# A four-layer graph network on one core: later loads held back at the seams between stages, two blocks without drain, result copies moved ahead of the activations

### What is the reference?

```python
edge_index = jnp.stack([src, dst])
h = relu(layernorm(x)); x = x + gin(h, edge_index, ...)      # segment_sum(h[src], dst), 512 -> 1024 -> 512 with batch norms
h = relu(layernorm(x)); x = x + gcn_two_layers(h, ...)       # twice: segment_sum(norm * (h @ W)[src], dst) + b
h = relu(layernorm(x)); x = x + paths(h, edge_attr, ...)     # 64 products of 32-wide segments per edge, summed at dst
h = relu(layernorm(x)); x = x + edge_mlp(h, edge_attr, ...)  # segment means in both directions, three products, PReLU
```

### What does the change do?

In `sum_segments` the copies of group g now stand between the root and the activations of group g+1, and the `ends` rows of a group go in one transfer in place of four. `add_cut_rows` no longer waits for the accumulating transfer: the wait stands ahead of the first gather, and the load of group 1 waits for it too; in `gcn` the load of group 2 waits for the first group's gathers. In `path_products`, `sum_messages` and `last_layer` the loads of edge attributes, nodes and sides wait for the first gathers or accumulations. The blocks of `path_products` and `sum_messages` end without the drain of GpSimd.

```diff
--- before.py
+++ after.py
@@ -799,7 +799,6 @@
 
     nc.gpsimd.indirect_dma_start(out=t.seg_in, out_offset=bass.IndirectOffsetOnAxis(ap=t.cut_dest[0][:, 0:1], axis=0),
                                  in_=t.cut_sum[:], in_offset=None, compute_op=ALU.add).then_inc(landed, 16)
-    pl.wait_ge(landed, 16)
 
 
 def make_cut_sum(nc, ctx, q, ends, name, psum):
@@ -932,29 +931,38 @@
                     norm_credit_scalar(a, norm)
                     a.sem_inc(relued, TILE_CREDIT)
 
-                def prepare(g, par, i):
+                def widen(g, par, i):
                     a.wait_ge(summed, tiles_two_before(g))
                     if first:
                         a.wait_ge(index.same_made, g + 1)
                     nc.scalar.copy(same[:, par], t.same[q][:, DS(g * GT, GT), :]).then_inc(widened, 1)
                     if normed:
                         norm_root(nc, a, norm, t, g, par, GT)
+
+                def bend(g, par, i):
+                    if normed:
                         a.wait_ge(norm.ready, group_done(g))
                         a.wait_ge(summed, tiles_two_before(g))
                         for k in range(GT):
                             nc.scalar.activation(z[:, par, k, :], x[:, g % SLOTS, k, :], ACT.Relu, bias=norm.shift[:, par, k:k + 1],
                                                  scale=norm.scale[:, par, k:k + 1]).then_inc(relued, 1)
 
+                def start(g, par, i):
+                    widen(g, par, i)
+                    bend(g, par, i)
+
                 def body(g, par, i, nxt):
                     if nxt:
-                        prepare(*nxt)
+                        widen(*nxt)
                     wait_uses(a, stored[par], 16 * i)
-                    wait_uses(a, kept[par], 16 * GT * i)
+                    wait_uses(a, kept[par], 16 * i)
                     for k in range(GT):
                         a.wait_ge(summed, tile_done(g, k))
                         nc.scalar.copy(out[:, par, k, :], psum[(GT * g + k) % banks][:]).then_inc(copied, 1)
-
-                edge_groups(a, prepare, body)
+                    if nxt:
+                        bend(*nxt)
+
+                edge_groups(a, start, body)
                 a.wait_ge(cut_added, 1)
                 nc.scalar.copy(t.cut_sum[:], psum[0][0:ET, :]).then_inc(cut_ready, 1)
 
@@ -982,7 +990,7 @@
 
                 edge_groups(pe, start, body)
                 for par in range(2):
-                    pe.wait_ge(kept[par], 16 * GT * (EG // 2))
+                    pe.wait_ge(kept[par], 16 * (EG // 2))
                 pe.wait_ge(copied, tile_done(EG - 1, GT - 1))
                 if first:
                     pe.wait_ge(index.cut_same_made, 1)
@@ -991,9 +999,8 @@
             @block.sync
             def _(sp):
                 def store(g, par, i, nxt):
-                    for k in range(GT):
-                        sp.wait_ge(copied, tile_done(g, k))
-                        sp.dma_start(ends[g * GT + k:g * GT + k + 1, :], out[P - 1:P, par, k, :]).then_inc(kept[par], 16)
+                    sp.wait_ge(copied, tile_done(g, GT - 1))
+                    sp.dma_start(ends[g * GT:(g + 1) * GT, :], out[P - 1:P, par]).then_inc(kept[par], 16)
                     sp.dma_start(table[DS(g * GR, GR), :].rearrange("(k p) d -> p k d", p=P), out[:, par]).then_inc(stored[par], 16)
                     if g == 2:
                         sp.dma_start(raw, weights).then_inc(w_loaded, 16)
@@ -1059,6 +1066,8 @@
             @block.sync
             def _(sp):
                 def load(g, par, i, slot, lap, tail):
+                    if isinstance(g, int) and g == 1:
+                        sp.wait_ge(cut_landed, 16)
                     wait_uses(sp, x_stored[par], 16 * i)
                     load_group(sp, xin[:, par], x, g, tail, loaded[par])
                     if isinstance(g, int) and g == 0:
@@ -1094,6 +1103,8 @@
                     nc.gpsimd.tensor_copy(index[:, par, 0:tiles], t.last[0][:, DS(g * GT, tiles)]).then_inc(indexed, 1)
                     pl.wait_ge(indexed, g + 1)
                     pl.sem_inc(sent, 1)
+                    if isinstance(g, int) and g == 0:
+                        pl.wait_ge(cut_landed, 16)
                     for k in range(tiles):
                         nc.gpsimd.indirect_dma_start(out=agg[:, par, k, :], out_offset=None, in_=t.seg_in,
                                                      in_offset=bass.IndirectOffsetOnAxis(ap=index[:, par, k:k + 1], axis=0)).then_inc(gathered[par], 16)
@@ -1770,6 +1781,10 @@
             @block.sync
             def _(sp):
                 def load(g, par, i, slot, lap, tail):
+                    if isinstance(g, int) and g == 1:
+                        sp.wait_ge(cut_landed, 16)
+                    if isinstance(g, int) and g == 2:
+                        sp.wait_ge(gathered[0], 64)
                     wait_uses(sp, used, tiles_four_before(g))
                     load_group(sp, xin[:, slot], rows, g, tail, loaded[slot])
                     if residual is not None:
@@ -1964,18 +1981,21 @@
 
             return o[:, 2 * n:2 * n + 2].rearrange("p s t k -> p (s t k)")
 
-        with nc.Block() as block:
+        with nc.Block(no_gpsimd_drain=True) as block:
             @block.sync
             def _(sp):
+                sp.dma_start(ids[:].rearrange("o a b -> o (a b)"), paths.rearrange("(o a) b -> o (a b)", o=1)).then_inc(consts, 16)
                 sp.dma_start(coef[:], coeffs.rearrange("(o d) -> o d", o=1).to_broadcast([P, PATHS])).then_inc(consts, 16)
-                sp.dma_start(ids[:].rearrange("o a b -> o (a b)"), paths.rearrange("(o a) b -> o (a b)", o=1)).then_inc(consts, 16)
 
                 def load_attr(batch):
                     if batch >= 2:
                         sp.wait_ge(multiplied, PATHS * (batch - 1))
                     sp.dma_start(attr[:, batch % 2], t.attr_sorted[batch * BT * P:(batch + 1) * BT * P, :].rearrange("(k p) d -> p k d", p=P)).then_inc(attr_loaded[batch % 2], 16)
 
+                sp.wait_ge(gathered[1], GT * 16)
                 load_attr(0)
+                for g in range(2, EG):
+                    sp.wait_ge(gathered[g], GT * 16)
                 load_attr(1)
                 for view, whole in raw:
                     sp.dma_start(view[:], whole).then_inc(raw_loaded, 16)
@@ -2344,6 +2364,7 @@
                     sp.dma_start(attr[:, i % SLOTS], t.attr_sorted[i * GR:(i + 1) * GR, :].rearrange("(k p) d -> p k d", p=P)).then_inc(attr_loaded[i % SLOTS], 16)
 
                 for i in range(SLOTS):
+                    sp.wait_ge(x_got[min(i, 1)], GT * 16)
                     load_attr(i)
                 for i in range(EG):
                     wait_copied(sp, 2 * i, GT - 1)
@@ -2401,8 +2422,12 @@
                     load_group(sp, x[:, j], rows, j, False, loaded[j])
                     if j == 0:
                         sp.dma_start(rest[:], slope.rearrange("(o d) -> o d", o=1).to_broadcast([P, 1])).then_inc(consts, 16)
-                sp.wait_ge(summed, 16 * (GT + 1))
-                for j in range(4):
+                    if j == 1:
+                        sp.wait_ge(summed, 32)
+                    if j == 2:
+                        sp.wait_ge(summed, 16 * (GT + 1))
+                        load_side(0, 0, False)
+                for j in range(1, 4):
                     load_side(j, j, False)
                 with sp.Fori(1, TURNS - 1) as turn:
                     for j in range(4):
```

### What does the profiler show before the change?

One profiled execution on the slowest core, in us unless ns is written; L12 is line 12 of the kernel. 1 busy time (PEld: TensorE's weight loads), 2 busy tenths in 40 slices (PEclk: granted clock), 3 DMA queues, 4 the chain that ended last, 5 costly groups with the idle time before them and its releaser, 6 DMA issues. The chain is left out here.

```text
span 2955.9 us, 38326 instructions
## 1 busy us (share of the span) xinstructions
PE 2506.4 (85%) x11495; PEld 1968.5 (67%) x11495; DVE 1883.8 (64%) x4253; ACT 1151.9 (39%) x1921; POOL 988.5 (33%) x964
## 2 busy tenths in 40 slices
PE   6768999998999996444999749997799399996998
PEld 3327888887888886431777517785567288884887
DVE  7556666665645455344888507775887366655887
ACT  2264444444434333345455421111322244433554
POOL 0232111104754003133332243222522457652444
PEclk8779999999999998567999889998899699998999
DMA  3277666665989866987677397996634568766774
GB/s 122 95 268 250 218 218 224 217 227 184 339 320 393 300 222 251 413 298 279 219 232 229 130 333 270 306 312 235 206 71 76 137 145 182 166 107 209 243 246 160
DMA packets 272519, 669.02 MB, mean 226 GB/s; under 512 B 32924, under 2 KB 36195, under 8 KB 259174
## 3 DMA queue, kind: packets, MB, share of 16 engines
q1 hardware_dynamic: 165786, 366.12, 34.5%
q0 software_dynamic: 65792, 178.28, 23.5%
q10 hardware_dynamic: 40800, 122.89, 10.8%
HBM read 382.56 MB, written 284.39 MB: 226 GB/s over the span
## 5 line engine op out<-in xcount | busy, mean ns | idle before, releaser
L154 PE MATMUL gcn_rps<-gcn_wh,gcn_al 128*128 128x512 f32 x632 | 250.4, 396 | 10.6 <-DVE gcn_al L1825 10.6
L154 PE MATMUL up_yps<-up_ah,up_wl 128*128 128x512 f32 (+1 forms) x640 | 247.7, 387 | 1.4 <-DVE up_al L1138 1.4
L154 PE MATMUL down_ps<-down_zh,pool_low 128*128 128x512 f32 (+1 forms) x640 | 246.8, 386 | 2.2 <-DVE down_zl L1584 2.2
L155 PE MATMUL down_ps<-down_zl,pool_high 128*128 128x512 f32 (+1 forms) x640 | 246.6, 385 | 0.0
L156 PE MATMUL down_ps<-down_zh,pool_high 128*128 128x512 f32 (+1 forms) x640 | 246.4, 385 | 0.0
L156 PE MATMUL gcn_rps<-gcn_wh,gcn_ah 128*128 128x512 f32 x632 | 246.4, 390 | 0.0
L155 PE MATMUL gcn_rps<-gcn_wl,gcn_ah 128*128 128x512 f32 x632 | 246.2, 389 | 0.0
L156 PE MATMUL up_yps<-up_ah,up_wh 128*128 128x512 f32 (+1 forms) x640 | 246.0, 384 | 0.0
L155 PE MATMUL up_yps<-up_al,up_wh 128*128 128x512 f32 (+1 forms) x640 | 245.7, 384 | 0.0
L1875 ACT CAST gcn_ah<-gcn_tps 128x512 fp32r<-128x512 f32 x158 | 84.1, 596 | 287.5 <-PE gcn_tps L1908 287.2
L1577 DVE CAST down_zh<-pool_z 128x512 fp32r<-128x512 f32 (+1 forms) x160 | 70.5, 443 | 186.2 <-PE down_ps L156 176.7
(11 more groups left out here) (412 smaller groups left out, 6346.7 us busy)
## 6 DMA issues: line engine op xcount, KB each, us to landing
y<-up_y ACTq DMA_DIRECT2D x38, 1024.0 KB, 4.1
pool_z<-y SPq DMA_DIRECT2D x19, 2048.0 KB, 11.3
sides<-down_const SPq DMA_DIRECT2D x20, 1024.0 KB, 13.0
seg_a<-gcnseg_out SPq DMA_DIRECT2D x20, 1024.0 KB, 6.0
up_x<-in_x SPq DMA_DIRECT2D x19, 1024.0 KB, 5.4
x<-up_x SPq DMA_DIRECT2D x19, 1024.0 KB, 4.4
y<-down_y ACTq DMA_DIRECT2D x19, 1024.0 KB, 5.4
pool_z<-y SPq DMA_DIRECT2D x19, 1024.0 KB
```

The source lines that it names most:

```text
L154: nc.tensor.matmul(out, wl, ah, start=first, stop=False)
L155: nc.tensor.matmul(out, wh, al, start=False, stop=False)
```

### What were the times without the change?

| | before |
|---|---|
| median of 3 runs | 2962.17 us |
| profiled execution | 2958.03 us, its span 2955.9 us |
| TensorE (PE) busy | 2506.4 us, 85% |
| VectorE (DVE) busy | 1883.8 us, 64% |
| ScalarE (ACT) busy | 1151.9 us, 39% |
| GpSimd (POOL) busy | 988.5 us, 33% |
| granted TensorE clock, 1380 to 1400 us | 0.50 |
| PE busy, 1360 to 1380, 1380 to 1400, 1400 to 1420 us | 11.23, 1.89, 10.71 us |
| PE busy, 2300 to 2320, 2320 to 2340 us | 3.39, 0.00 us |
| ACT in one group of the segment stage of `gcn0` | cast 0.63, root 0.31, activations 2.93, copies 2.01 us |

### What was predicted before the run?

TensorE was taken as busy throughout most stages, so gains lie where it idles, in segment stages and seams. Terms 5 + 3 + 7 + 15 + 2 + 5 + 3 = 40 us; 37 off 2962 gives 2925 us, range 2906 to 2946.

### What happened to the run time?

New time over old: 0.9916, so faster.

The changed kernel takes 2938.03 us (median of four runs, 2935.57 to 2941.87) beside 2963.43 us for the kernel before: ratio 0.9916, 95% interval 0.9902 to 0.9929, about 25 us faster. The profiled execution takes 2936.11 us, its span is 2934.2 us.

A forecast was written before the change was run, and what follows sets the result against it.

The forecast's parts named there:

- the held loads: Seams of gin_up, gcn0, gcn1 and starts of the last three blocks: holding loads brings 15 + 2 + 3 us.
- The segment stages: Segment stages: copies moved into ScalarE's wait bring 5 us in gcn0 and 3 in layer 0, single ends transfers 7 us.
- the new order of the copies: Segment stages: copies fill ScalarE's 1.43 us wait, 0.5 us a group kept; 5 us in gcn0, 3 us in layer 0.
- the single transfer of the last rows: Ends of three segment stages: one transfer for four (3.34 us) gives about 2.4 us back each, 7 us in all.
- sums at a low clock: Segment stage of gcn0: moved copies need the same group's sums, which take TensorE 5.22 us where its clock is low.
- The drains: Barrier into sum_messages, where GpSimd stands 10.38 us: without the drain about 5 us come off.
- the last two starts: Starts of the last two blocks, sum_messages and last_layer: the change brings perhaps 3 us.
- The rival of the prediction: Whole kernel slower, 2975 us: copies wait for low-clock sums, held loads arrive late behind gathers; chance of slower 0.04.

### Why the change was faster, and by less than forecast

The forecast was 37 us off, in a range of 16 to 56; 25 us came. Direction and range held. The terms were not right one by one.

**The main cause.** Two parts make the gain, and the held loads, which were to bring half of it, bring little. The new segment stages alone brought the kernel from 2959.4 to 2941.9 us (ratio 0.9936), and the two missing drains alone to 2947.5 us (0.9953). Everything that holds loads back, alone, made it 2955.3 us (0.9987). The first two gains, 0.64 and 0.47%, add to 1.11%; the changed kernel with its late holds undone, those of `path_products`, `sum_messages` and `last_layer`, gained 1.16%, and with them 0.84%.

**The segment stages: right.** In these stages ScalarE's copies of one group's sums were moved into its wait ahead of the next group's activations, and four stores of last rows became one. The prediction gave 8 us to the new order of the copies and 7 us to the single transfer of the last rows. By the traces the stages are 14.4 us shorter with both alone, and 5.5 us with the single transfer alone, so the order is worth about 9 us: by the difference of these two traces 5.3 in layer 0's stage (forecast 3), 4.3 in that of `gcn0` (forecast 5) and nothing in the third, as forecast. The single transfer was put at 7 us and brought 5.5. The reasoning on the order held too: the wait of 1.43 us for the coefficients vanished and the undisturbed pace fell from 6.99 to 5.43 us a group, but not all along the stage. The forecast named only sums at a low clock as what would take the rest; the trace shows three waits, 1.03 us for such a sum, 1.45 us for a gather's statistics and 2.80 us for a store that had not freed its buffer.

**The drains: the mechanism right, the size half.** The drain is a wait of GpSimd at the end of a block, which the change leaves out behind `path_products` and `sum_messages`. 5 us were forecast, from the barrier behind `path_products`. Without the drains that gap fell from 11.8 to 5.3 us, and the end of `sum_messages` became 3.6 us shorter as well: 10 us by the trace. The forecast gave the second drain nothing; GpSimd's last transfer there had been issued 3.9 us before the block's last copy ended, and the next block nevertheless started 3.6 us sooner without the drain.

**The held loads: the step that failed.** At six places, `gin_up`, `gcn` twice and the starts of the last three blocks, later loads now wait for the first gathers or accumulations. The prediction read the first gathers' wait beside the loads as a wait because of the loads, at every seam alike, and counted 20 us (6 in `gcn0`, 6 in `gcn1`, 3 in `gin_up`, 2 in `path_products`, 3 at the last two starts). Measured alone, all holds together gave about 4 us.

- In `gcn0` it was as forecast: four 1 MB loads had stood beside the accumulating transfer, and with three of them held the stage is 6 to 7 us shorter.
- In `gin_up` only one load could be held, and it had been issued 4.7 us into the accumulating transfer. From the start of the accumulating transfer to the first gather it was 7.6 us (215.45 to 223.02) and became 6.4 (209.70 to 216.12), the gathers then took 8.3 us in place of 7.4 until VectorE had the first four, and the stage's length shows nothing beyond its scatter (496.0 to 499.2 us over all kernels).
- In `gcn1` the gathers came 2.7 us sooner and then took 1.6 us longer, because the held loads were let go just as the gathers began. Letting them go after the first four gathers shortened that stretch from 10.8 to 7.7 us, yet the time stayed (0.9920 beside 0.9916): the next group then waited 4.44 us, and in `gcn0` the same later release made the stage 2.7 us longer. That the saving is lost in the rest of `gcn1` because the transfers fill it is only argued: DMA is busy 0.86 of `gcn1` and 0.70 of `gcn0` in the changed kernel, but the length of `gcn1` varies from 292.6 to 299.5 us between kernels, more than the seam is worth.
- In `path_products` the sign was wrong. The statistics came 3.9 us sooner, but the held 2 MB of attributes had become the last thing to arrive. In the changed kernel they are issued at 2045.87 us and the first product starts at 2061.04, VectorE having been idle for 10.63 us; with the attributes loaded at once it was idle for 3.97 us, for its activations.
- In `sum_messages` the start became 2.0 us longer in the changed kernel, and not shorter. In `last_layer` it is 30.5 us, before 29.6; kernels without this hold have up to 30.3, so a loss is not shown there, but neither is a gain.

With the late holds undone and all else kept the kernel took 2927.1 us, ratio 0.9884 (0.9866 to 0.9902), so the change as it is gives back part of its own gain: 9 us by the times, whose intervals just touch, 4 to 5 us by the starts of these stages. The stretch in which the attributes arrive shows how, here in the row of the changed kernel's stretches (length, busy time of TensorE, its weight loads, VectorE, ScalarE and GpSimd, granted clock, DMA share, GB/s):

```profile
2046.00:2061.00 15.00, 0.00 (x0) 0.00 (x0) 3.72 (x14) 5.67 (x9) 11.35 (x13) 0.50 0.97 348
```

DMA is busy 0.97 of these 15 us, since GpSimd goes on issuing gathers (13 in this stretch, one tile of 256 KB each), and TensorE does nothing. The Trainium skill says on the page "DMA: Bandwidth & Descriptors", section "Queues, rings and completion order", that each DMA engine takes turns, a packet at a time, between the queues that have work for it. By that rule a load issued behind a stream of gathers gets a share of the engines and not its turn after them, and the trace agrees: 2 MB over 15 us are some 140 GB/s of the 348.

**The rival of the prediction,** 2975 us, had two parts. Held loads that arrive late behind the gathers did come, and cost the 4 to 9 us above. Copies that wait for sums at the low clock and so free the gather buffers later are seen in two groups of the segment stage of `gcn0`, where the copies wait about 2 us each (0.61, 1.03 and 0.27 us in the later one); it does not set the stage, which is 5.5 us shorter than before.

The single gains (0.64, 0.47 and 0.13%) add to 1.24%, the whole change gave 0.84%. Of the gap of 12 us some 3 are found: 2.0 us that `sum_messages` lost at its start only in the kernels that have both the hold and no drain there, and 1.1 us more at the start of `path_products`. The rest is about as large as the uncertainty of the four ratios together and stays open.

### What carries over to other kernels?

Holding a load back paid here only where what is freed comes last and what is held does not: before moving it, work out when the held data will be needed and what it will then share the queues with, above all where gathers run on for tens of microseconds. Look at each seam by itself; a wait beside traffic is no proof that the traffic causes it, as one of six places showed the gain that was read from it. A wait between two steps of the same engine, such as a root and the activations that need it, and a drain that nothing behind it needs, were the surer gains here: the first could be read from the rows of the kernel before, and of the two drains the first, while the second was missed.

### What did the runs show of the hardware?

- The drain of GpSimd at the end of a block cost 6.6 us right behind an accumulating transfer, and 3.6 us at the end of `sum_messages`, where the last transfer was issued by 2659.19 us and the block's last copy, on another engine, ended at 2663.05 (kernel before); it was not free there either.
- How long the accumulating transfer of 40 rows of 2 KB held up its waiter at `gcn0` depended on the loads beside it: from the end of its issue to the first gather it took 3.5 us beside one 1 MB load (1380.61 to 1384.13 in the changed kernel, and 3.5 us with the holds alone), and before, beside four, 7.2 us until the copy of the index that stood ahead of the gather. The Trainium skill gives on the page "DMA: Bandwidth & Descriptors", section "Anatomy of one DMA — SWDGE (gpsimd) path", about 2.0 us and the bytes over 436 GB/s for one transfer, which would be an estimate of 2.2 us for these 80 KB. The measured times are longer, and they decide here.
